# First feed-forward product of a two-layer attention kernel, written as three float32r terms

### Which function is being tuned?

```python
xn = layernorm(x, ln3_g, ln3_b)
h = jax.nn.gelu(xn @ w1.T + b1, approximate=False)   # w1: 1024 x 256
x = x + (h @ w2.T + b2)                              # w2: 256 x 1024
```

### What does the change do?

It does four things.

1. `w_1` is split once, by GpSimd in step 10 of A2: a cast to float32r gives the high part, a subtraction the low part, each 128 x 2048. The high part is put in `Kst[1]`, the low part in `Qst[2]`, after the scores that read that stack.
2. Each block of normalised columns is split in the same way, 128 x 1024 for each part, into half a stack each. For blocks 0 and 1 GpSimd does it in steps 14 and 15 of A2, ahead of the bias additions; for blocks 2 and 3 at `t_ln3` in the plan after A2.
3. Stage `up` takes for each chunk and each k three float32r products (high x high, high x low, low x high), six matmuls where there were two fp32 ones. TensorE waits for the splits.
4. In `AFTER_A2` the block `("down", 1)` goes ahead of `("up", 2)`.

```diff
 AFTER_A2 = [("t_a2", 2), ("t_a2", 3), ("up", 0), ("out_2", 2), ("out_2", 3), ("norm", 2, 2), ("norm", 2, 3),
-            ("up", 1), ("down", 0), ("t_ln3", 2), ("t_ln3", 3), ("up", 2), ("down", 1), ("up", 3),
+            ("up", 1), ("down", 0), ("t_ln3", 2), ("t_ln3", 3), ("down", 1), ("up", 2), ("up", 3),
             ("down", 2), ("down", 3)]
...
+        def ffn_half(tile):
+
+            return tile.rearrange("p n t -> p (n t)").rearrange("p (k f) -> p k f", k=KC)
+
+        W1_HIGH, W1_LOW = ffn_half(Kst[1]), ffn_half(Qst[2])
+        normed = [ffn_half(tile) for tile in (Qst[0], Kst[0], Qst[1], Kst[2])]
+        N_HIGH, N_LOW = [x[:, :, 0:BLK] for x in normed], [x[:, :, BLK:2 * BLK] for x in normed]
...
+            if stage == "up":
+                return normed_split, tb + 1
...
-                        last = mm(ps[:, 0:BLK], w_1[:, k, i * P:(i + 1) * P], fm[:, k, tb * BLK:(tb + 1) * BLK],
-                                  start=(k == 0), stop=(k == KC - 1))
+                        for n, (w1, x) in enumerate(((W1_HIGH, N_HIGH), (W1_HIGH, N_LOW), (W1_LOW, N_HIGH))):
+                            last = mm(ps[:, 0:BLK], w1[:, k, i * P:(i + 1) * P], x[tb][:, k, :],
+                                      start=(k == 0 and n == 0), stop=(k == KC - 1 and n == 2))
...
             pe.wait_ge(in_ffn, 32)
+            pe.wait_ge(w1_split, 1)
             between(AFTER_A2)
...
+            def scores_over(t):
+
+                pool.wait_ge(st_done, (A2.t0 + t) * QUAD)
+
+            def split_w1():
+
+                pool.wait_ge(in_ffn, 32)
+                scores_over(0)
+                gp.tensor_copy(W1_HIGH, w_1).then_inc(w1_high, 1)
+                pool.wait_ge(w1_high, 1)
+                scores_over(10)
+                gp.tensor_tensor(W1_LOW, w_1, W1_HIGH.bitcast(FP32), ALU.subtract).then_inc(w1_split, 1)
+
+            def split_normed(tb):
+
+                columns = slice(tb * BLK, (tb + 1) * BLK)
+                pool.wait_ge(*READ["t_ln3", tb, KC - 1])
+                scores_over((12, 14, 16, 16)[tb])
+                gp.tensor_copy(N_HIGH[tb], fm[:, :, columns]).then_inc(normed_high, 1)
+                pool.wait_ge(normed_high, tb + 1)
+                gp.tensor_tensor(N_LOW[tb], fm[:, :, columns], N_HIGH[tb].bitcast(FP32), ALU.subtract) \
+                  .then_inc(normed_split, 1)
...
+                    elif stage == "t_ln3":
+                        split_normed(tb)
...
+                    if att is A2 and t == 10:
+                        split_w1()
+                    for w in att.products(t):
+                        if w[0] == "t_ln3" and w[2] == KC - 1:
+                            split_normed(w[1])
                     for w in att.chores(t - 1):
                         if w[0] == "norm":
                             add_bias(w[1], w[2])
```

More of the change, by code:

```diff
@@ L368, in xattn_kernel @@
         parts_stored = [sem(f"parts_stored{n}") for n in range(SB)]
+        w1_high = sem("w1_high")
+        w1_split = sem("w1_split")
+        normed_high = sem("normed_high")
+        normed_split = sem("normed_split")
         stat_ready = sem("stat_ready")
@@ L480, in input_of @@
             before = {"proj_q1": "t_ln1", "proj_k1": "t_ln1", "vals_s": "t_ln1", "proj_q2": "t_ln2",
-                      "out_1": "t_a1", "out_2": "t_a2", "up": "t_ln3"}
+                      "out_1": "t_a1", "out_2": "t_a2"}
             if stage in before:
```

### What did one profiled run look like?

One profiled execution on the slowest core, in us unless ns is written; L12 is line 12 of the kernel. 1 busy time (PEld: TensorE's weight loads), 2 busy tenths in 40 slices (PEclk: granted clock), 3 DMA queues, 4 the chain that ended last, 5 costly groups with the idle time before them and its releaser, 6 DMA issues.

```text
span 803.0 us, 13587 instructions
## 1 busy us (share of the span) xinstructions
PE 727.7 (91%) x5200; PEld 357.5 (45%) x5200; DVE 533.9 (66%) x851; ACT 441.1 (55%) x802; POOL 153.5 (19%) x341
## 2 busy tenths in 40 slices
PE   7668699588999999999999999998989997999998
PEld 3334345335333333333433433333454564566767
DVE  3546664897999999999899898852477774230001
ACT  4446444121888888888676677666635644323120
POOL 7354240431000000000001013150143223030000
PEclk9879889899999999999999999997999999999999
DMA  8995425446605050505014010019155500000001
GB/s 272 199 245 118 88 57 176 60 133 154 98 2 82 2 82 3 81 2 82 2 28 56 2 26 2 21 46 134 22 139 130 101 3 1 1 7 20 27 14 39
DMA packets 39088, 55.36 MB, mean 69 GB/s; under 512 B 8944, under 2 KB 24048, under 8 KB 39024
## 3 DMA queue, kind: packets, MB, share of 16 engines
q1 hardware_dynamic: 38256, 54.02, 32.1%
q10 hardware_dynamic: 768, 0.48, 0.2%
HBM read 36.31 MB, written 17.25 MB: 67 GB/s over the span
## 4 chain that ended last, share of the span: by engine, by line
PE 59%; DVE 22%; DMA 8%; ACT 4%; issue 3%; POOL 2%; SPq 1%; DVEq 0%; POOLq 0%; ACTq 0%
DVE nm L1074 15%; PE PV L827 14%; PE ST L811 11%; PE ST L719 5%; PE ST L715 5%; PE SM L754 5%; PE SM L706 3%; PE SM L696 3%; DMA V<-mrow 2%; PE SM L700 2%; PE PV L719 2%; PE PV L715 2%; PE SM L776 2%; PE SM L759 2%; PE ST L706 2%
## 5 line engine op out<-in xcount | busy, mean ns | idle before, releaser
L958 ACT ACTIVATE prob<-ST 128x512 f32<-128x512 f32 (+1 forms) x640 | 349.5, 595 | 169.9 <-PE ST L811 154.9
L1074 DVE TENSOR_REDUCE nm<-SM 128x2 f32<-128x1024 f32 x256 | 308.7, 1221 | 14.2 <-PE SM L754 12.6
L827 PE MATMUL PV<-prob,Vst 128*32 128x256 f32 (+1 forms) x2304 | 204.4, 427 | 5.4 <-ACT pvT L947 2.8
L811 PE MATMUL ST<-stacks 64*128 64x512 f32 (+1 forms) x608 | 171.7, 486 | 4.4 <-ACT prob L958 2.3
L754 PE MATMUL SM<-stacks 64*128 64x512 f32 x512 | 109.6, 421 | 18.0 <-DMA stacks<-k_rows 8.4
L811 PEld LDWEIGHTS ST<-stacks 64*128 64x128 f32 (+1 forms) x608 | 62.0, 174 | 139.5 <-ACT prob L958 103.5
L1077 DVE TENSOR_REDUCE nm<-SM 128x4 f32<-128x308 f32 x128 | 58.0, 472 | 51.0 <-PE SM L759 49.9
L827 PEld LDWEIGHTS PV<-prob,Vst 128*32 128x32 f32 x2304 | 46.3, 109 | 95.9 <-issue 68.4
L1029 DVE TENSOR_TENSOR X<-ST,X 128x256 f32<-128x256 f32 x18 | 7.5, 422 | 90.5 <-PE ST L719 73.7
L754 PEld LDWEIGHTS SM<-stacks 64*128 64x128 f32 x512 | 49.4, 187 | 39.8 <-DVE nm L1074 23.7
L947 ACT ACTIVATE pvT<-PV 128x512 f32<-128x512 f32 x48 | 28.8, 599 | 32.9 <-PE PV L827 32.9
(11 more groups left out here) (114 smaller groups left out, 706.4 us busy)
## 6 DMA issues: line engine op xcount, KB each, us to landing
stacks<-q_parts SPq DMA_DIRECT2D x72, 128.0 KB, 4.8
q_parts<-split SPq DMA_DIRECT2D x16, 384.0 KB
q_rows<-parts SPq DMA_DIRECT2D x16, 256.0 KB
k_rows<-parts SPq DMA_DIRECT2D x16, 256.0 KB
stacks<-q_rows SPq DMA_DIRECT2D x16, 256.0 KB
stacks<-k_rows SPq DMA_DIRECT2D x16, 256.0 KB
V<-q_parts SPq DMA_DIRECT2D x24, 128.0 KB, 4.4
fm<-in_xT SPq DMA_DIRECT2D x4, 512.0 KB, 7.9
```

The lines of the kernel that those rows point to most:

```text
L811: mm(ST[0:att.keys, n % 3, :], keys_of(att, g, h, kt), QST[att.name][g % att.buffers][rows, at, j * BLK:(j + 1) * BLK], start=True, stop=T ...
L827: last = mm(PV[h * 32:(h + 1) * 32, queries], Vst[:, g % 2, kt, h, :], prob[:, t % 2, h, queries], start=(kt == 0 and first == 0), stop=(k ...
L958: act_fn(prob[0:att.keys, t % 2, h, :], ST[0:att.keys, n % 3, :], ACT.Exp, scale=SCALE if att.whole else 1.0).then_inc(exp_done, 1)
L1074: ins = vec.tensor_reduce(nm2[:, q % 2, c, tile, 2 * n:2 * n + 2], ps.rearrange("p (s k) -> p s k", s=2), AX.X, ALU.max, negate=True)
```

### What were the times without the change?

| | |
|---|---|
| median of 3 runs | 805.42 us (802.87 to 807.0) |
| the profiled execution | 804.78 us, of which the span is 803.0 us |
| mean granted TensorE clock | 0.962 |
| TensorE busy | 727.7 us, 91% |
| VectorE busy | 533.9 us, 66% |
| ScalarE busy | 441.1 us, 55% |
| GpSimd busy | 153.5 us, 19% |

### What was expected?

TensorE was taken as the bound after the last attention, from 680.8 us on. Matmuls -13.4, gap -0.4 and normalisation +1.6 gave -12.2 us, so 793.0 us was forecast against the 805.42 median, range 789.5 to 798.5.

### Did it help?

The kernel now needs 1.2% less time.

The changed kernel takes 797.43 us in the median of 4 runs (792.22 to 798.83), the kernel before 806.21 in 4. The ratio is 0.9883, with a 95% interval of 0.9849 to 0.9918, so 1.2% or about 9 us are gone. The forecast was 793.0 with 12.2 us gone. The two profiled executions took 804.78 and 797.48 us, 7.3 apart.

What follows compares the result with a forecast made beforehand.

Steps and rivals of the forecast that it cites:

- Matmuls: Up blocks after the last attention: six float32r matmuls per chunk at 0.216 us make 10.37 us against 13.73; 13.4 us less.
- The gap: TensorE's wait ahead of up 2 for the normalised columns goes once down 1 stands there: 0.4 us less, bound 0.3 to 0.7.
- the move's cover: Down 1 ahead of up 2 covers GpSimd's splits of blocks 2 and 3; uncovered, the first would hold TensorE 4 us.
- GpSimd's prices: Cast and subtraction per split: 1.2 + 2.3 us for 1024 columns, 2.4 + 4.6 for w_1, whose split costs nothing.
- The normalisation: VectorE's normalisation of block 1, late in the last attention, takes 3.01 us beside GpSimd instead of 1.37: 1.64 us more.
- The clock: TensorE's lower clock late in the last attention: a longer wait may bring one or two microseconds more, or none.
- up blocks: Sign in the feed-forward part: 10.4 us per block, made of 48 records; over 12 us would make the forecast wrong.
- the missing wait ahead of up 2: Sign after the transposes of blocks 2 and 3: TensorE no longer waits before up 2.
- step 12: Sign in the last attention: the transposed maxima come no later than before, despite the w_1 split ahead of their parts.
- Rival C: Up products: weight loads lie open, each matmul costs 0.319 us, a block 15.3, the kernel 813 us; chance 0.06.
- Rival D: Up products: 128-row float32r is written as two records like fp32, 110 us more, about 915 us; chance 0.02.
- rival B: Last attention: GpSimd is late, splits cost 1.7 times, perhaps 6 us lost instead of 1.6, about 798 us; chance 0.15.

Runs made afterwards that it cites:

- e1: The changed kernel with up 2 put ahead of down 1 again, as before the change: 804.0 us in 10 runs, ratio 0.9972 to the kernel before.
- e9: The changed kernel run once more without any edit, beside two variants on one chip: 796.1 us, ratio 0.9896 to the kernel before.

### Why was the prediction right?

The direction, the cause and the range held, the range by 1 us: the size came out at 9 us where 12.2 was forecast, since the matmuls gave 2.6 us less than forecast, and steps 14 and 15 cost 0.9 more. Term by term:

- **Matmuls, -13.4.** This term was mis-sized. The pitch was put at 0.216, between bounds of 0.2145 and 0.227, and it is 0.2265, at the upper bound. That the bound held is luck: it was set at half of the way to 0.24, and no row stood behind the half. Eight chunks of six make 10.9 us, the four blocks with their starts 44.1 (11.0, 11.1 and 22.0), so 10.8 less than before instead of 13.4. "Nothing but the number of rows differs from the measured one" led me to the bf16 pitch, though the 0.24 that I had from L754 itself was the row of the same type. Between 0.216 and 0.24, 0.2265 lies near the middle.
- **The gap, -0.4.** It was 0.5, and the move's cover, put at 4 us, was 3.85 of wait in e1, and 1.5 of lower clock behind it that I hadn't counted.
- **GpSimd's prices.** Cast 1.04 and 1.89 us, forecast 1.2 and 2.4; subtraction 2.35 and 4.53, forecast 2.3 and 4.6. The w_1 split costs nothing, as forecast.
- **The normalisation, +1.6.** The place and the cause were right, and the size depends on where it meets the subtraction: +1.3 in the changed kernel's profile, +2.75 (4.12 - 1.37) in the seven other profiles with its order and its subtraction in one piece. I had forecast nearly 3.0 us for it, which happens to lie between 2.65 and 4.12. The price came from the earlier trace rows, where the GpSimd instructions beside it are 0.7 us long; here one of 2.34 us was under way. The splits alone, with the move, cost 3 us by the runs, where my terms make 1.2.
- **The clock** was named as one or two microseconds. In the profile it took 1.2 us in sum, which was left out of the sum and stands in the range; in e9 it took nothing. In the first profile it began ahead of this stage's first split, so the longer wait that I had suspected didn't bring it. The 2.0 us ahead of step 10 are no part of any term.

Together: the forecast for the profile was -12.2. The profile has -11.8 after up 0's start (-10.8 and -0.5, and -0.5 at the seams between the stages) and +2.5 in steps 14 and 15, which makes -9.3, and +2.0 ahead of any change, so -7.3. The runs give about -9. Of the signs named, up blocks (11.0 us), the missing wait ahead of up 2, GpSimd's prices and step 12 came out within 0.6 us of what was said; the pitch didn't, and up 0 started at 685.3 and not near 682.4, 0.7 us ahead of the 686 that would have counted as wrong.

Rival C, open weight loads, fell: its pitch was 0.32. The sentence of the Trainium skill that I cited for it (TensorE: Matmul & The Clock Gate, The mechanism) does not hold for this case; with all 128 rows in use, loads of 128 columns hide under a stream of 0.213 us. The same section also lets a load run ahead when it goes to the background weight buffer, which would fit; no run here tells one reading from the other. Rival D fell with 192 records for 192 matmuls (144 in ST and 48 in PV). Of rival B the slower splits did not come (4.53 and 2.35 us, no wait in step 12); its loss in steps 14 and 15 did, at 2.3 to 3.3 us over the profiles instead of 6.

### What carries over to other kernels?

An fp32 matmul of 512 columns is 0.858 us here and three float32r ones are 0.68, so a block of products gives back 2.7 us (13.73 less 11.0). Its split takes 3.4 us of GpSimd, and that of w_1 6.4 once, so the exchange pays only while the splits lie under something. Give a moved or added GpSimd instruction with two inputs a place where VectorE reads PSUM or is idle, and look at the whole length of it: here a short VectorE instruction on the path that started 0.55 us into it ended only 0.14 us after it. Other offsets and lengths were not tried. Where a stage needs such a split right after it, put a stage of the same engine that doesn't need it in between.

### What was not expected of the hardware?

A float32r matmul costs 13 ns beyond its columns (0.2265 us for 512, 0.120 for 256), a bf16 one of the same size 3 ns (0.216), and narrower weights did not take the 13 ns away (0.230 us with 64 columns). A VectorE instruction from memory to memory of 0.38 to 0.41 us took 1.93 when it started 0.55 us into a GpSimd subtraction of 2.34 us; the same pair of engines ran without any loss while VectorE read PSUM, in steps 10 to 12, under a subtraction of 4.53 us. The runs of one kernel in one sitting spread over 5 to 13 us. This doesn't come from the end: from up 0 on, both profiles of the changed kernel and both of the bias first take 110.4 us. Up to the value product of step 10 alone the thirteen profiles lie 6.5 us apart. Why moving the bias first gained 5.5 us between the medians is open in part: the trace accounts for 2 to 3 us, and no run isolates the rest.
